# A routing gate worked inside the steps of the sequence mixer in front of it

## Chip, cores and metric

The kernel runs on one core of a Trainium2 chip. The metric is device time of one execution in microseconds (us). Engines are named as in the profile's rows: PE is TensorE, ACT ScalarE, DVE VectorE, POOL GpSimd, SP SyncE.

## What is computed

Two transformer-like blocks on x of 16 sequences x 512 tokens x 128 channels (float32). Block 0 is attention and an expert-choice layer; nothing there changes. Block 1 is a sequence mixer and a token-choice expert layer:

```python
# mixer, x normalized over channels first; residual = its input
uv = x @ in_proj_w + in_proj_b; u, v = uv[..., :D], silu(uv[..., D:])
v = conv3(v)                                   # three taps along time, per channel
h_t = a * h_(t-1) + ssm_b * v_t; y_t = ssm_c * h_t + ssm_d * v_t
out = (u * silu(y)) @ out_proj_w + out_proj_b
x = x + layernorm(out + residual) * ln_w + ln_b
# gate and experts, on layernorm(x), E = 8, the 2 best experts of each token
y = rmsnorm(layernorm(x)); vals, idx = top_k(y @ gate_w.T, 2)
w = softmax(vals)
x = x + layernorm(x) + sum of w * (silu(y @ W1) * (y @ W2)) @ W3 over the 2 experts
```

## The kernel before

Tokens lie on 128 partitions; a sequence is 4 tiles of 128 tokens (TT = 4), 64 tiles in all, kept in `x_all`. The stages follow one another, each a block of five hand-written instruction streams that end in a barrier.

`mixer` handles one sequence per step, skewed over three steps: in step s the streams work on the input side of sequence s (ACT normalizes it to `xn`, PE transposes and multiplies it, ACT takes Silu), on the convolution and scan of s - 1 (DVE: two taps, the scan, the combine; ACT: Silu; DVE: `z`), and on the output side of s - 2 (PE: out product into `psO`; DVE: its statistics; ACT: `hn`; POOL: product with ln_w, sums with ln_b and x_all). Once a step DVE's small chain (L1528 to L1538) turns the statistics of sequences s + 1 and s - 2 into variances, and POOL makes their inverse roots (L1395, a power) and shifts, for which ACT waits. SP loads each sequence two steps ahead, and at the end all constants and matrices of the expert layer (`loads`). The middle steps are a hardware loop, the first four and last four are written out (`skewed`).

`gate` then runs over four groups of 16 tiles (NG = 4, GT = 16). Per group: DVE takes statistics of x_all (`measure`), POOL the inverse roots, DVE writes normalized rows into the table rows (`make`), PE transposes them and makes logits, DVE picks the two best experts, their weights and, with PE's running counts, each token's slot in the expert's list (`route`). Then POOL scatters the rows: per tile two indirect transfers of 128 rows of 548 bytes into `expert_tab` in HBM, at most four in flight, 128 in all (L1723). ACT also scales x_all in place to x + layernorm(x) (L1908), which SP writes to `out`; after the last group DVE makes the tables of counts for the experts, and SP writes padding rows behind each list.

`experts` starts behind the gate's barrier: 72 pairs of tiles are loaded from `expert_tab`, worked through, and added to `out` by POOL.

Of the kernel before, what the change touches and what calls it, by code (L numbers as in the profile page):

```python
# [13 lines left out]
F32 = mybir.dt.float32  # L14
BF16 = mybir.dt.bfloat16
F16 = mybir.dt.float16
I32 = mybir.dt.int32
# [1302 lines left out]
def mixer(nc, x_all, xbuf, ident, win, wout, prm, rows, loads, nb):  # L1320

    with ExitStack() as ctx:
# [13 lines left out]
        waited = sb("waited", [P, 1], F32)  # L1336
# [18 lines left out]
        s_w, s_p, s_set, s_xs, s_hs, s_n, s_r, s_xn, s_tr, s_xT, s_uv, s_vs, s_c0, s_c, s_dv, s_y, s_ys, s_z, s_o, s_open, \  # L1355
            s_bias, s_hn, s_t1, s_x3, s_pre, s_v, s_ahead = (sem(n) for n in (
                "weights", "powers", "set", "x_stats", "h_stats", "chain", "shift", "xn_ready", "turned", "xT_ready", "uv_ready",
                "v_ready", "conv0", "conv", "dv_ready", "y_ready", "silu_y", "z_ready", "out_ready", "residual_in_psum", "bias_parts",
                "hn_ready", "t1_ready", "x3_ready", "prepared", "v_product", "loaded_ahead"))
        s_ld = [sem(f"loaded{n}") for n in range(2)]  # L1360
        CHAIN = 7
# [3 lines left out]
        block = ctx.enter_context(nc.Block())  # L1365

        @block.sync
        def _(sp):
            def load(n, b):
                sp.dma_start(x_all[:, bass.ds(TT * b, TT), :], xbuf[:, bass.ds(TT * b, TT), :]).then_inc(s_ld[n], 16)  # L1370
            for n in range(2):
                load(n, n)
            for dst, src in ((prm_s[:], prm), (win_s[:], win), (wout_s[:], wout)):
                sp.dma_start(dst, src).then_inc(s_w, 16)
            with sp.Fori(0, nb // 2 - 1) as i:
                for n in range(2):
                    sp.wait_ge(s_xs, 2 * i + n + 1)
                    load(n, 2 * i + n + 2)

            for dst, src in loads:  # L1380
                sp.dma_start(dst, src).then_inc(s_ahead, 16)
            sp.wait_ge(s_ahead, 16 * len(loads))

        @block.gpsimd
        def _(pool):
# [3 lines left out]
            pool.wait_ge(s_set, 3)  # L1389
# [8 lines left out]

            factors(-1, 0, TT)

            def step(s, n):
                b = s - 2
                if live(s + 1, nb) or live(b, nb):
# [3 lines left out]
                    if live(b, nb):  # L1407
                        if not isinstance(b, int) or b:
                            pool.wait_ge(s_hn, b)
                            pool.wait_ge(s_x3, b)  # L1410
# [3 lines left out]
                if live(b, nb):  # L1414
# [6 lines left out]
            skewed(pool, nb, step)  # L1421

        @block.tensor
        def _(pe):
            pe.wait_ge(s_w, 16 * (TT + 3))

            def step(s, n):
# [7 lines left out]
                if live(s - 1, nb):  # L1435
# [9 lines left out]
                    i.then_inc(s_open, 1)  # L1445
                if live(s, nb):
# [13 lines left out]
            skewed(pe, nb, step)  # L1460

        @block.scalar
        def _(act):
# [5 lines left out]
            act.activation(decay[:], col(LA), ACT.Exp, scale=-1.0).then_inc(s_set, 1)  # L1469

            def step(s, n):
                m = 1 - n
                if live(s, nb):
# [6 lines left out]
                    i.then_inc(s_xn, 1)  # L1480
                    act.wait_ge(s_tr, s + 1)
# [7 lines left out]
                if live(s, nb):  # L1489
# [5 lines left out]
                    act.activation(c0[n][:], vs[n][:, 1:T + 1], ACT.Identity, bias=col(CB), scale=col(W1)).then_inc(s_c0, 1)  # L1495
                if live(s - 1, nb):
                    b = s - 1
                    act.wait_ge(s_y, b + 1)
# [12 lines left out]
            skewed(act, nb, step)  # L1511

        @block.vector
        def _(dve):
# [29 lines left out]
            dve.wait_ge(s_set, 4)  # L1544
            dve.tensor_scalar(decay[:], decay[:], 1.0, None, ALU.add).then_inc(s_pre, 1)
            dve.wait_ge(s_pre, 1)
            dve.reciprocal(decay[:], decay[:]).then_inc(s_pre, 1)
            dve.tensor_tensor(bc[:], col(SB), col(SC), ALU.mult).then_inc(s_pre, 1)
            dve.wait_ge(s_pre, 3)
            dve.tensor_copy(decayb[:], decay[:].to_broadcast([P, T])).then_inc(s_pre, 1)  # L1550
            dve.wait_ge(s_pre, 4)
# [15 lines left out]

            def step(s, n):
# [14 lines left out]

                tap(0)
                if live(s - 2, nb):
# [6 lines left out]
                if live(s + 1, nb) or live(s - 2, nb):  # L1592
# [5 lines left out]
                    chain(s + 1, 0 if live(s + 1, nb) else TT, 2 * TT if live(s - 2, nb) else TT)  # L1598
                if live(s - 1, nb):
# [3 lines left out]
                    dve.tensor_tensor_scan(hs[m][:], decayb[:], vl[m][:], 0.0, ALU.mult, ALU.add).then_inc(s_c, 1)  # L1603
                    dve.wait_ge(s_c, 3 * b + 3)
                    dve.wait_ge(s_dv, b + 1)
                    dve.scalar_tensor_tensor(out=hs[m][:], in0=hs[m][:], scalar=bc[:, 0:1], in1=dv[m][:], op0=ALU.mult, op1=ALU.add)\
                       .then_inc(s_y, 1)
# [10 lines left out]
            skewed(dve, nb, step)  # L1618


OUT_DMAS = 6
NPAIR = 72
PAIR = 2 * P
CAP = NB * T + PAIR
PADDED = E * CAP + PAIR


def ahead_loads(nc, ctx, nb, gwT, rmsw, W1T, W2T, W3T, cst):

    nt = nb * TT  # L1630
    shapes = dict(gate_w=([P, E], F32), rms_w=([P, 1], F32), iotae=([P, GT, E], F32), w12=([P, E, 2, DE], F32),
                  w3s=([P, len(FC), E, C], F32), tri=([P, P], BF16), ones=([P, P], BF16),
                  iota=([P, P], F32), slotb=([P, GT, E], F32), ids=([P, nt], I32), pad=([P, 2, YP], F32), turns=([P, NPAIR], F32))
    a = {name: ctx.enter_context(nc.sbuf_tensor("ah_" + name, shape, dt)) for name, (shape, dt) in shapes.items()}
    loads = [(a["gate_w"][:], gwT), (a["rms_w"][:], rmsw), (a["iotae"][:], cst["c_iotae"]), (a["w12"][:, :, 0], W1T),
             (a["w12"][:, :, 1], W2T), (a["tri"][:], cst["c_tri"]), (a["ones"][:], cst["c_ones"]), (a["iota"][:], cst["c_iota"][:, 0:P]),
             (a["slotb"][:], cst["c_slotb"]), (a["ids"][:], cst["c_ids"]), (a["pad"][:], cst["c_pad"]), (a["turns"][:], cst["c_turns"])]
    loads += [(a["w3s"][0:w, f], W3T[P * f:P * f + w]) for f, w in enumerate(FC)]
    return a, loads


NG = 4
FLIGHT = 4
GT = NB * TT // NG


def gate(nc, x_all, ident, ahead, emap, rowb, lim, ytab, out, nb):

    nt = nb * TT
    with ExitStack() as ctx:  # L1650
        sb = lambda name, shape, dt=F32: ctx.enter_context(nc.sbuf_tensor("gt_" + name, shape, dt))
        sem = lambda name: ctx.enter_context(nc.semaphore("gt_" + name))
        gws, rmsw, iotae, w12, tri, ones, iota, slotb, ids, pad, turns = (ahead[n] for n in (
            "gate_w", "rms_w", "iotae", "w12", "tri", "ones", "iota", "slotb", "ids", "pad", "turns"))
        rows = sb("table_rows", [P, nt, YP])
        zeros = sb("zeros", [P, C])
        stats = sb("stats", [P, nt, 6])
        a_, b_, mean, minus, var, acc_a, acc_b = (sb(n, [P, nt]) for n in (
            "a", "b", "mean", "minus_mean", "var", "acc_a", "acc_b"))
        vv, rr, mhalf = (sb(n, [P, NG, 2, GT]) for n in ("variances", "roots", "mhalf"))  # L1660
        warm = sb("warm", [P, 1])
# [44 lines left out]
        def _(pool):  # L1706
# [19 lines left out]
            for g in range(NG):  # L1726
                if g + 1 < NG:
                    powers(g + 1)
# [492 lines left out]
```

## Time and profile before

| what | us |
|---|---|
| median of 3 runs (1630.39 to 1641.84) | 1636.04 |
| the profiled execution's own time | 1633.06 |
| its span, first to last instruction | 1630.6 |
| mixer and gate stages, from the trace | 919.6 to 1298.4 |

Times in the profile are us from the start of the span. A row of the timeline gives start, duration, engine, line, instruction, tile written and tiles read, and in brackets the idle time of the engine before it with what ended it. Busy tables give us per engine and, in brackets, instructions. The granted clock is that of TensorE, as a share of full speed.

### The profile page before, as it was taken

To read this page: it belongs to the slowest core of one execution; us is meant where nothing else is said; L and a number is where in the kernel's file an instruction comes from. 1 tells how busy PE (TensorE), PEld (TensorE's weight loads), DVE (VectorE), ACT (ScalarE), POOL (GpSimd) and SP (SyncE) were. 2 spreads that over 40 slices of the span, in tenths; PEclk is the share of its full clock that TensorE was granted. 3 is DMA by queue.
4 is the path that set the end of the run, shared out by engine and by line. 5 is a ranking of instruction groups with operands and counts; after the bars stand their busy time and mean duration, and the time that the engine had idled before them with its cause. 6 is when DMAs were issued, how large, how long until landed. Compare 5 with 4: busy or idle time off the path is not lost. (4 is left out here: it accounts for less than half of the span.)

```text
span 1630.6 us, 31518 instructions
## 1 busy us (share of the span) xinstructions
PE 1099.8 (67%) x9300; PEld 718.8 (44%) x9301; DVE 965.9 (59%) x2372; ACT 788.8 (48%) x1732; POOL 909.9 (56%) x971
## 2 busy tenths in 40 slices
PE   1788888888768888578018066625220099999996
PEld 1333333343323333267008034425220078888885
DVE  2888887888768887467763288857213033333332
ACT  1477776777657777311304076644011045454552
POOL 1456555566436563343015367765777547677776
PEclk7899999999889999755559598865555599999998
DMA  4533333343224442264005311401223134444443
GB/s 104 159 92 87 96 87 88 96 107 96 77 58 106 92 99 77 82 213 146 5 27 129 63 33 33 131 7 52 75 74 109 60 41 66 60 66 62 67 65 38
DMA packets 101238, 131.37 MB, mean 81 GB/s; under 512 B 23442, under 2 KB 72658, under 8 KB 97410
## 3 DMA queue, kind: packets, MB, share of 16 engines
q0 software_dynamic: 40608, 44.17, 16.8%
q1 hardware_dynamic: 52466, 72.62, 14.3%
q10 hardware_dynamic: 8032, 12.93, 2.2%
q8 instruction: 69, 1.13, 0.3%
q14 instruction: 63, 0.52, 0.1%
HBM read 65.79 MB, written 63.33 MB: 79 GB/s over the span
## 5 line engine op out<-in xcount | busy, mean ns | idle before, releaser
L551 DVE TENSOR_REDUCE mx<-psS 128x2 f32<-128x768 f32 (+3 forms) x384 | 387.7, 1041 | 123.9 <-PE psS L442 118.0
L622 ACT ACTIVATE probs<-psE 128x512 f32<-128x512 f32 (+2 forms) x768 | 351.9, 524 | 129.4 <-PE psE L456 126.1
L344 POOL TENSOR_SCALAR_AFFINE_SELECT probs<-probs 128x512 f32<-128x512 f32 x256 | 161.1, 639 | 256.4 <-ACT probs L622 256.3
L2079 POOL DMA_INDIRECT out<-ex_y,ex_xg x144 | 223.7, 1554 | 110.6 <-DVE ex_y L2061 83.2
L456 PE MATMUL psE<-qop,kop 63*128 63x512 bf16 (+3 forms) x1024 | 188.4, 310 | 53.4 <-ACT probs L622 28.0
L468 PE MATMUL psY<-probs,vaug 128*32 128x512 f32 (+3 forms) x2048 | 171.3, 454 | 10.1 <-POOL probs L344 10.1
L1723 POOL DMA_INDIRECT expert_tab<-gt_table_rows,gt_idx x128 | 123.6, 966 | 43.4 <-issue 37.6
L442 PE MATMUL psS<-kop,qop 61*128 61x128 bf16 (+3 forms) x1024 | 142.9, 309 | 0.0
L2061 DVE TENSOR_SCALAR ex_y<-ex_psY,ex_wc 128x128 f32<-128x128 f32 x144 | 43.9, 346 | 152.7 <-DMA out<-ex_y,ex_xg 93.7
L437 PE MATMUL psS<-maskq,spread 64*128 64x128 bf16 (+2 forms) x1536 | 116.5, 226 | 15.3 <-DVE mx L551 15.2
L2010 PE MATMUL ex_psY<-ah_w3s,ex_h 128*128 (+1 forms) x864 | 110.7, 278 | 11.2 <-DVE ex_h L2067 11.1
L2048 DVE TENSOR_TENSOR ex_h<-ex_psG,ex_up 128x512 f32<-128x512 f32 x72 | 49.6, 689 | 113.6 <-PE ex_psG L1996 113.6
L456 PEld LDWEIGHTS psE<-qop,kop 63*128 63x128 bf16 x1024 | 61.9, 95 | 123.3 <-ACT probs L622 87.5
L2010 PEld LDWEIGHTS ex_psY<-ah_w3s,ex_h 128*128 128x128 f32 (+1 forms) x864 | 103.3, 193 | 14.1 <-issue 14.1
L437 PEld LDWEIGHTS psS<-maskq,spread 64*128 64x128 bf16 x1536 | 54.9, 96 | 118.5 <-DVE mx L551 51.6
L2022 ACT ACTIVATE ex_ws<-ah_w 128x704 f32 x72 | 56.9, 790 | 74.0 <-PEq L1650 65.2
L468 PEld LDWEIGHTS psY<-probs,vaug 128*32 128x32 f32 x2048 | 55.0, 112 | 84.0 <-issue 46.9
L1993 PE MATMUL ex_psU<-ex_xT,ex_ws 128*128 128x256 f32 x288 | 76.0, 387 | 1.7 <-ACT ex_xT L2033 1.7
L1856 PE MATMUL gt_psX<-ident,gt_table_rows 128*128 128x128 f32 x64 | 16.9, 430 | 87.2 <-DVE gt_table_rows L1765 87.2
L1996 PE MATMUL ex_psG<-ex_xT,ex_ws 128*128 128x256 f32 x288 | 75.7, 386 | 0.0
L1983 PE MATMUL ex_psX<-ident,ex_xg 128*128 128x128 f32 x144 | 27.9, 276 | 70.7 <-DMA ex_xg<-expert_tab 70.7
L1145 POOL DMA_INDIRECT ec_xg<-norm_tab,idx x16 | 15.5, 969 | 92.1 <-POOLq L898 87.5
(322 smaller groups left out, 2296.7 us busy)
## 6 DMA issues: line engine op xcount, KB each, us to landing
y_scr<-ysb SPq DMA_DIRECT2D x64, 256.0 KB, 2.7
qkv_scr<-parts SPq DMA_DIRECT2D x32, 384.0 KB, 2.6
ex_xg<-expert_tab SPq DMA_DIRECT2D x72, 137.0 KB, 2.1
qop<-qkv_scr POOLq DMA_DIRECT2D x30, 192.0 KB, 4.8
kop<-qkv_scr POOLq DMA_DIRECT2D x30, 192.0 KB, 6.4
pj_num<-y_scr SPq DMA_DIRECT2D x16, 256.0 KB
pj_rec<-rec_scr SPq DMA_DIRECT2D x16, 256.0 KB
x_scr<-x_all ACTq DMA_DIRECT2D x16, 256.0 KB, 3.4
```

Source lines behind the costliest of these rows:

```text
L344: pool.affine_select(diag, diag, [[0, HG], [1, P]], ALU.is_ge, 0.0, base=0, channel_multiplier=-1).then_inc(s_msk, 1)
L437: pe.matmul(out[:, :, P * j + lo:w], spread[rows, lo // HALF], maskq[rows, 0:nh, 0:P - lo], start=(lo == 0), stop=False, skip_group_check= ...
L442: mm = pe.matmul(out[:, h, :], half(qop[n], p, ROW_MAX)[:, hh, P * j:P * j + P], half(kop[n], p, ROW_MAX)[:, hh, 0:w], start=False, stop=( ...
L456: mm = pe.matmul(ring_bank(st, u)[:, W[j] * h:W[j] * h + W[j]], half(kop[m], p, ROW_END)[:, hh, P * j:P * j + P], half(qop[m], p, ROW_END) ...
L468: mm = pe.matmul(psY[32 * h:32 * h + 32, P * k:T], vaug[m_v][:, k, HG * e_v + h, :], probs[e_v % 2][k][:, h, :], start=(k == 0), stop=(k = ...
L551: dve.tensor_reduce(out, src, AX, ALU.max).then_inc(s_su, 1)
L622: act.activation(probs[st % 2][j][:, 2 * p + h0:2 * p + h0 + nh, :].rearrange("p h q -> p (h q)"), ring_bank(st, k)[:, 0:nh * W[j]], ACT.E ...
L1723: pool.indirect_dma_start(ytab, bass.IndirectOffsetOnAxis(ap=idx[:, g, k, t:t + 1], axis=0), rows[:, GT * g + t, :], None).then_inc(s_tab[ ...
L1993: i = pe.matmul(psU[n][:, f], ws[n][:, 0, P * f:P * f + P], xT[n][:], start=True, stop=True)
L1996: i = pe.matmul(psG[n][:, f], ws[n][:, 1, P * f:P * f + P], xT[n][:], start=True, stop=True)
L2010: i = pe.matmul(psY[:, m, a], h[m][0:wd, f, P * a:P * a + P], flat(w3s[0:wd, f, e, :]), start=(f == 0), stop=(f == len(FC) - 1))
L2079: pool.indirect_dma_start(out, bass.IndirectOffsetOnAxis(ap=at, axis=0), y[m][:, a], None, compute_op=ALU.add)\
```

## The change

The gate's block is gone. Its work is done in the mixer's steps, in eight groups of two sequences (NG = 8, GT = 8 tiles), and the mixer's steps, now all written out, run from 0 to 23 in place of 17 (LAST = 2 NG + 7). `group(s, lag)` gives group g at step s = 2 g + lag. So group g has its variances made in step 2g + 4, its rows in 2g + 5, its routing in 2g + 6, and its 16 scatters in 2g + 7 and 2g + 8, eight each.

On POOL the product and the sum at the end of each step (L1416 to L1420) go; on DVE they come at the start of the next step, then the statistics of the finished tiles behind the small chain:

```diff
 # POOL
+            def scatter(g, lo, hi):
+                pool.wait_ge(s_idx, g + 1)
...
+                for j in range(lo, hi):
+                    t, k = j // 2, j % 2
+                    n = 2 * GT * g + j
+                    if n >= FLIGHT:
+                        pool.wait_ge(s_tab[n % FLIGHT], 16 * (n // FLIGHT))
+                    pool.indirect_dma_start(ytab, bass.IndirectOffsetOnAxis(ap=idx[:, g, k, t:t + 1], axis=0),
+                                            trow[:, GT * g + t, :], None).then_inc(s_tab[n % FLIGHT], 16)
...
                     factors(s, 0 if live(s + 1, nb) else TT, 2 * TT if live(b, nb) else TT)
+                halves = [(group(s, 7), 0), (group(s, 8), GT)]
+                for g, lo in halves:
+                    if g is not None:
+                        scatter(g, lo, lo + 3)
                 if live(b, nb):
-                    pool.tensor_tensor(t2[:], x_all[:, bass.ds(TT * b, TT), :], rows_s[:, 2], ALU.add)
-                if live(b, nb):
-                    pool.wait_ge(s_hn, b + 1)
-                    pool.tensor_tensor(t1[:], hn[n][:], rows_s[:, 1], ALU.mult).then_inc(s_t1, 1)
-                    pool.wait_ge(s_t1, b + 1)
-                    pool.tensor_tensor(waited[:], mhalf[:, 0:1], mhalf[:, 0:1], ALU.add)
-                    pool.tensor_tensor(x_all[:, bass.ds(TT * b, TT), :], t1[:], t2[:], ALU.add).then_inc(s_x3, 1)
+                    if b:
+                        pool.wait_ge(s_x3, b)
+                    pool.tensor_tensor(t2[:], x_all[:, TT * b:TT * b + TT, :], rows_s[:, 2], ALU.add).then_inc(s_t2, 1)
+                for g, lo in halves:
+                    if g is not None:
+                        scatter(g, lo + 3, lo + GT)
+                if (g := group(s, 4)) is not None:
+                    pool.wait_ge(s_var, g + 1)
+                    pool.tensor_tensor(rr[:, g], vv[:, g], ghalf[:], ALU.pow).then_inc(s_gp, 1)
 # PE, in step s, at the places told below
+                pe.wait_ge(s_y, b + 1)                              # turn_y(b)
...
+                    k = pe.transpose(psX[:, P * t:P * t + P], trow[:, TT * b + t, 0:C], ident[:])
...
+                if (g := group(s, 5)) is not None:
+                    turn_y(2 * g)
+                    logits(2 * g)
+                    turn_y(2 * g + 1)
+                if (g := group(s, 6)) is not None:
+                    slots(g)
 # ACT, in step s, behind hn of s - 2
+                if (g := group(s, 5)) is not None:
+                    act.wait_ge(s_acc, 3 * g + 3)
...
+                            i = act.activation(trow[:, t, 0:C], x_all[:, t], ACT.Identity, bias=ybias[:, t:t + 1],
+                                               scale=rr[:, g, 1, t - GT * g:t - GT * g + 1])
...
+                    copy_y(2 * g)
+                if (g := group(s, 6)) is not None:
...
+                        i = act.activation(x_all[:, t], x_all[:, t], ACT.Identity, bias=acc_b[:, t:t + 1], scale=acc_a[:, t:t + 1])
 # DVE, in step s
+                r = s - 3
+                if live(r, nb):
+                    dve.wait_ge(s_hn, r + 1)
+                    dve.tensor_tensor(t1[:], hn[1 - n][:], rows_s[:, 1], ALU.mult).then_inc(s_t1, 1)
                 tap(0)
+                if live(r, nb):
+                    dve.wait_ge(s_t1, r + 1)
+                    dve.wait_ge(s_t2, r + 1)
+                    dve.tensor_tensor(x_all[:, TT * r:TT * r + TT, :], t1[:], t2[:], ALU.add).then_inc(s_x3, 1)
...
                     chain(s + 1, 0 if live(s + 1, nb) else TT, 2 * TT if live(s - 2, nb) else TT)
+                if live(r, nb):
...
+                        i = dve.bn_stats(gstats[:, t], x_all[:, t])
...
+                if (g := group(s, 6)) is not None:
+                    route_first(g)
...
                     dve.tensor_tensor_scan(hs[m][:], decayb[:], vl[m][:], 0.0, ALU.mult, ALU.add).then_inc(s_c, 1)
+                if (g := group(s, 5)) is not None:
+                    row_factors(g)
+                if g is None and (g := group(s, 6)) is not None:
+                    route_second(g)
...
+                if (g := group(s, 6)) is not None:
+                    route_weights(g)
+                    route_slots(g)
+                if (g := group(s, 4)) is not None:
+                    measure(g)
```

`turn_y` and the rest stand on PE behind all of the step's older work; `logits(2g + 1)` of step 2g + 6 stands between the out product with what opens `psO`, and the transposes of `xn`. On ACT `copy_y(2g + 1)` follows `xn`, and a Tanh of half the difference of the two best logits, in place of the Exp, stands between c0 and the Silu of y. `row_factors` (three small instructions) waits for POOL's power of its group. The table rows are made by ACT, no longer by DVE. The two scalings of the experts' matrices on ACT, at the gate's start before, come after the last step.

On SP ten small constants are loaded behind the first loads, the experts' matrices right behind x load 5 (now each x load is written out), and the zero rows, the padding, eight output writes (one per group) and the padding rows follow the x loads in that order.

`copy_y` copies a transposed sequence from PSUM, with one buffer in place of two; the transposes of the gate use the mixer's `psX`, and the logits, slots and counts share one PSUM bank. DVE's count tables and SP's padding rows follow the last step as they followed the last group.

## Rows read from the trace of the kernel before

**Rows 1.** Busy time by stage: window, length, then PE, PEld, DVE, ACT, POOL, clock, DMA.
```profile
958.00:1056.00 98.00, 64.79 (x274) 44.17 (x272) 85.87 (x242) 67.89 (x142) 77.43 (x66) 0.84 0.23 73
...
1091.00:1121.00 30.00, 11.37 (x64) 10.85 (x64) 20.14 (x96) 14.09 (x23) 11.46 (x5) 0.50 0.03 10
...
1121.00:1295.00 174.00, 34.58 (x196) 32.65 (x196) 49.21 (x198) 27.49 (x67) 134.54 (x130) 0.50 0.24 82
```

**Rows 2.** Timeline of POOL in the gate (start, duration, instruction).
```profile
1121.04 1.08 POOL L1723 DMA_INDIRECT expert_tab<-gt_table_rows,gt_idx  x1 [4.93 <-DVE gt_idx L1805]
...
1161.42 5.46 POOL L1714 TENSOR_TENSOR gt_roots<-gt_variances,gt_mhalf 128x32 f32<-128x32 f32 x1
...
1293.18 0.95 POOL L1723 DMA_INDIRECT expert_tab<-gt_table_rows,gt_idx  x1 [0.30 <-issue]
```

**Rows 3.** The scatters' own line, with durations, idle time before them and landing.
```profile
L1723 POOL DMA_INDIRECT expert_tab<-gt_table_rows,gt_idx x128: 954/958/1167, 1121.0 to 1293.2; - x128
...
  issue: 37.6, 124
...
DMA to landing us min/median/max: 2.3/2.3/4.9
```

**Rows 4.** Timeline of POOL in three places of the mixer's steps.
```profile
993.31 2.58 POOL L1395 TENSOR_TENSOR mx_nrm_rstd<-mx_nrm_veps,mx_mhalf 128x8 f32<-128x8 f32 x1 [0.96 <-DVE mx_nrm_veps L1538]
...
996.13 1.26 POOL L1413 TENSOR_TENSOR mx_t<-x_all,mx_rows 128x512 f32<-128x512 f32 x1
...
1008.16 1.72 POOL L1420 TENSOR_TENSOR x_all<-mx_t 128x512 f32 x1
```

**Rows 5.** Groups of DVE, 958 to 1056 us: busy, mean ns | idle before.
```profile
L1581 DVE SCALAR_TENSOR_TENSOR mx_c<-mx_vs,mx_prm,mx_c 128x512 f32<-128x512 f32 x11 | 11.2, 1018 | 0.0
...
L1520 DVE BATCH_NORM_STATS2 mx_stats<-x_all 128x6 f32 (+1 forms) x44 | 9.5, 280 | 0.0
...
L1528 DVE TENSOR_TENSOR mx_nrm_a<-mx_stats 128x8 f32<-128x8 f32 x11 | 8.2, 745 | 0.0
```

**Rows 6.** Timeline of DVE: a wide product, then a measure and a routing.
```profile
932.35 0.69 DVE L1558 TENSOR_TENSOR mx_bias_rest<-mx_rows,mx_bias_hi 65x512 f32<-65x512 f32 x1
...
1128.18 0.19 DVE L1748 TENSOR_TENSOR gt_a<-gt_stats 128x16 f32<-128x16 f32 x1
...
1129.40 0.34 DVE L1757 TENSOR_SCALAR gt_variances<-gt_var 128x16 f32<-128x16 f32 x1
...
1132.26 0.29 DVE L1776 TENSOR_REDUCE gt_top<-gt_psL 128x16 f32<-128x128 f32 x1 [2.52 <-PE gt_psL L1865]
...
1139.44 0.18 DVE L1805 CAST gt_idx<-gt_sums 128x32 int32<-128x32 f32 x1
```

**Rows 7.** Timeline of PE and ACT in the gate.
```profile
1106.50 1.09 PE L1856 MATMUL gt_psX<-ident,gt_table_rows 128*128 128x128 f32 x4
...
1107.39 1.71 PE L1865 MATMUL gt_psL<-ah_gate_w,gt_yT 128*128 128x8 f32 x8
...
1107.64 0.60 ACT L1895 ACTIVATE gt_yT<-gt_psX 128x512 f32<-128x512 f32 x1 [1.95 <-PE gt_psX L1856]
...
1115.97 6.25 ACT L1908 ACTIVATE x_all<-x_all,gt_acc_b,gt_acc_a 128x128 f32<-128x128 f32 x16
```

**Rows 8.** Timeline of DVE and of POOL at one moment.
```profile
1234.27 0.76 DVE L1828 TENSOR_TENSOR gt_cmp<-gt_last,ah_iota 128x576 f32<-128x576 f32 x1
1234.69 1.17 POOL L1723 DMA_INDIRECT expert_tab<-gt_table_rows,gt_idx  x1 [0.30 <-issue]
```

**Rows 9.** Timeline of ACT at the gate's start.
```profile
1091.22 1.28 ACT L1897 ACT_TABLE_LOAD   x1 [5.76 <-PEq L1322]
```

**Rows 10.** Timeline of SP at the gate's end.
```profile
1235.28 8.92 SPq L1702 DMA_DIRECT2D expert_tab<-ah_pad  x8
1298.39 3.66 SPq L1965 DMA_DIRECT2D ex_xg<-expert_tab  x4
```

**Rows 11.** Transfers issued: KB each, us to landing.
```profile
ah_w<-W1T SPq DMA_DIRECT2D x1, 1408.0 KB, 6.9
```

More of the change, by code:

```diff
@@ new lines, in mixer @@
+        part = gb("part", [P, E])
+        idx = gb("idx", [P, NG, 2, GT], I32)
+        cnt, cnt2, tiles, last, onesf = (gb(n, [P, E]) for n in ("cnt", "cnt2", "tiles", "last", "onesf"))
+        padrow = gb("padrow", [P, E], I32)
+        full = gb("full", [P, E, NPAIR])
+        cmp, full2 = gb("cmp", [P, NPAIR, E]), gb("full2", [P, NPAIR, E])
+        ef, rel, e7, firsts, empty, rowf, limf = (gb(n, [P, NPAIR]) for n in ("ef", "rel", "e7", "firsts", "empty", "rowf", "limf"))
+        psM = ctx.enter_context(nc.psum_tensor("gt_psM", [P, 4, GT, E], F32))
@@ new lines, in mixer @@
+        psL, psS, psN = [psM[:, 0], psM[:, 1]], psM[:, 2], psM[:, 3, 0]
+        s_c2, s_var, s_gp, s_y, s_gtr, s_yT, s_lr, s_d, s_ex, s_mask, s_slot, s_idx, s_acc, s_base, s_scaled, s_rd, \
+            s_pad, s_out = (gsem(n) for n in (
+                "chain", "variances", "powers", "y_ready", "turned", "yT_ready", "logits_ready", "difference", "tanh_ready",
+                "masks", "slots", "index_ready", "factors", "base_ready", "matrices_scaled", "logits_read",
+                "pad_rows", "output_written"))
@@ L1361, in mixer @@
+        s_tab = [gsem(f"table_written{n}") for n in range(FLIGHT)]
+        LAST = 2 * NG + 7
         CHAIN = 7
@@ L1365, in mixer, with group @@
         block = ctx.enter_context(nc.Block())
+        def group(s, lag):
+            g = (s - lag) // 2
+            return g if (s - lag) % 2 == 0 and 0 <= g < NG else None
         @block.sync
@@ L1598, in step @@
                     chain(s + 1, 0 if live(s + 1, nb) else TT, 2 * TT if live(s - 2, nb) else TT)
+                if live(r, nb):
+                    dve.wait_ge(s_x3, r + 1)
+                    for t in range(TT * r, TT * r + TT):
+                        i = dve.bn_stats(gstats[:, t], x_all[:, t])
+                    if r % 2:
+                        link(i)
+                if (g := group(s, 6)) is not None:
+                    route_first(g)
                 if live(s - 1, nb):
@@ new lines, in step @@
+                if (g := group(s, 6)) is not None:
+                    route_weights(g)
+                    route_slots(g)
+                if (g := group(s, 4)) is not None:
+                    measure(g)
+            for s in range(LAST + 1):
+                if s == 4:
+                    dve.wait_ge(s_ahead, 16 * SMALL)
+                    dve.tensor_scalar(gws[:], gws[:], rmsw[:, 0:1], None, ALU.mult).then_inc(s_scaled, 1)
+                step(s, s % 2)
+            dve.wait_ge(s_slot, NG + 1)
@@ L1829, in _ @@
             dve.tensor_reduce(ef[:], cmp[:], AX, ALU.add)
[L1830 to L1831 removed]
+            link(dve.tensor_tensor(full2[:], cmp[:], row(tiles), ALU.mult))
+            link(dve.tensor_reduce(rel[:], full2[:], AX, ALU.add))
             link(dve.tensor_tensor(rel[:], iota[:, 0:NPAIR], rel[:], ALU.subtract))
@@ L2128, in two_blocks_kernel @@
             ahead, loads = ahead_loads(nc, ctx, nb, gwT, rmsw, W1T, W2T, W3T, cst)
-            mixer(nc, x_all, x_scr, ident, win, wout, prm, rows, loads, nb)
             emap, rowb, lim = (sb(ctx, n, [P, w * NPAIR], I32) for n, w in (("emap", 1), ("rowb", 1), ("lim", 1)))
-            gate(nc, x_all, ident, ahead, emap, rowb, lim, expert_tab, out, nb)
+            mixer(nc, x_all, x_scr, ident, win, wout, prm, rows, ahead, loads, emap, rowb, lim, expert_tab, out, nb)
             experts(nc, ident, ahead, emap, rowb, lim, expert_tab, out, nb)
```

479 lines of the change are left out of this document (209 added, 270 removed).

## The prediction

> **What bounds the kernel now.** Read first the table of busy time by stage. The mixer's steps run as a tight loop: eleven of them fill 98 us, 8.9 us each, with VectorE 88% and GpSimd 79% busy. The gate behind them is another picture: 30 us of start-up with every engine below 70%, then 174 us in which GpSimd is busy 77% and nobody else above 30% [rows 1]. The timeline of GpSimd says what those 174 us are: 128 row scatters (L1723) one after another, the first at 1121.04, the last ending at 1294.13, with two power instructions among them [rows 2]. The pitch of a scatter follows: (1293.18 - 1121.04 - 2 x 5.66) / 127 = 1.27 us, of which 0.96 is the instruction [rows 3] and the rest the gap behind it. Before 124 of the 128 the engine waited for nothing that the profile shows; one lands 2.3 us after issue [rows 3], and four are allowed in flight, 5.1 us, so landings hold up none. So the gate costs what GpSimd's scatters cost, 162 us, plus its start-up, while in the mixer GpSimd is idle a fifth of the time and loses more to work that VectorE could do. The chain of waits that ended last does not reach back over the barrier in front of the experts, whose first load is issued at 1298.39 [rows 10]; so the gate is read from the timeline. The experts' stage (from there to the end) is not touched, and I take it as it is.
>
> **The mark from which I count.** GpSimd's factors of step s (power and shift, L1395) come once per step. Those of step 7 begin at 993.31 [rows 4]. In the changed kernel the first scatters stand right behind them. From there to the end of the last scatter it is now 1294.13 - 993.31 = 300.8 us. What follows that (landing, barrier, experts) and what precedes step 3 stay.
>
> **Steps 3 to 6, before any scatter.** VectorE gets per step the product and the sum of L1416 and L1420, 0.7 us each by its row for a 512-wide product [rows 6], and four statistics of 0.28 that overlap to 0.95 [rows 5]: 2.35 us, 9.4 over four steps. What it gets back: GpSimd's sum holds it up now. L1528 takes 0.75 on average where the same kind of instruction takes 0.19 elsewhere, and L1581 1.02 [rows 5, 6] where one of 576 elements takes 0.76 [rows 8], as both are two-input instructions running against the sum at L1420, itself stretched to 1.72 [rows 4]: about 1.0 per step, -4. The product now waits on VectorE for ScalarE's hn, 0.4 per step, 1.6, with all of VectorE's step queued behind it. Two measures (the small chain that follows the statistics) take 1.56 each on 16 tiles from first to last row [rows 6], 1.4 on 8: 2.8. The routing of group 0 falls in step 6: today's takes 7.4 us from first to last row at 128 elements [rows 6]; at 64 elements some 27 instructions are 0.06 shorter each, 5.6. Last, step 5 puts a new wait in front of TensorE's out product of step 6: ScalarE writes 8 table rows (6.25/16 = 0.39 each, 3.1), copies a transpose (0.6), TensorE transposes twice (1.1 each) and makes logits (0.86 for four) [rows 7]. That is 6.9 us behind hn, of which VectorE fills some 2 with product, tap and sum: 5. Sum 9.4 - 4 + 1.6 + 2.8 + 5.6 + 5 = 20. So step 7's factors come at about 1013. Bounds: 14 if TensorE runs these at its other clock level and routing hides in waits, 26 if nothing does.
>
> **A pair of steps with scatters.** Steps 7 to 17 carry eight scatters each. GpSimd per step: factors 2.82 (start to start of the next instruction), t2 1.3 [rows 4], eight scatters 10.16; every second step the power of a group, 16 values per partition. That size is not in the trace; 8 take 2.58 [rows 4] and 32 take 5.46 [rows 2], so by a straight line 3.5. A pair: 2 x 14.28 + 3.5 = 32.1. To this I add two unknowns. (a) Scatters beside a busy VectorE: the longest of all 128 took 1.17 against 0.96 [rows 3], with a two-input VectorE instruction of 0.76 beside it [rows 8]. Bounds 0 and 0.2 each; I take 0.08, since such instructions fill about a third of VectorE's step: 1.3 a pair. (b) The other engines being late. Count from the end of a power: hn is done at 4.5, ScalarE's rows at 7.6, copy, logits and transposes 10.3, out product (eight products, twice the 1.09 of four [rows 7]) 12.5, then statistics, tap and the small chain, 15.3; GpSimd is ready for it at 14.3 to 14.9. Nearly level: 1.3 a pair with the hops between engines. The even step has routing and measure on VectorE, which end some 3 us before GpSimd wants them; the indices are wanted one step later still. VectorE's work of a pair is 2 x (7.8 [rows 1] + 2.35 - 1.1) + 5.6 + 1.4 + 0.3 = 25.4, inside 35. A pair is 32.1 + 1.3 + 1.3 = 34.7, with 32 and 40 as bounds, the upper one if VectorE's 25.4 is lengthened by each of its new waits (for hn, t2, the power, TensorE).
>
> Queued behind GpSimd's new waits is the next step's work: its wait for the indices holds t2 and the next factors, and the wait for a group's variances holds the factors, for which ScalarE waits. Both sources are ahead by the count above.
>
> **The end.** After step 16: step 17 14.3; step 18 eight scatters and the last power, 13.7; steps 19 to 22 four times 10.16. With five pairs: 5 x 34.7 + 14.3 + 13.7 + 40.6 = 242.1. Group 7's routing, about 15 us after its power, is done while groups 5 and 6 still scatter (30 us); the count tables and pads (8.92 us of issues [rows 10]) and the scaling of the expert matrices lie beside group 7's own 20 us of scatters. If that cover were gone, the scaling is the largest piece, some 5 us. The matrices' loads move on SyncE to step 1, ahead of x loads 6 and later; one lands in 6.9 us [rows 11] and x 6 is read three steps after, so nothing waits. Eight output writes in place of four, all waited for on SyncE far ahead of the last scatter: 0.
>
> **Tanh in place of exp, in the middle of the Silus.** A table load takes 1.28 us, today once for the gate [rows 9]. Whether Tanh shares a table with Silu no row shows: 0 or two loads per group, 16 x 1.28 = 20 us of ScalarE at most. They stand where ScalarE waits for VectorE's maxima and for hs, so most hide; I take 0, and 6 at the other end. The Trainium skill (ScalarE: Activation LUTs, Table sets: the hidden batching unit) lists tanh in the set of exp and in that of sigmoid, and has kernels group calls by set, as each change loads a table. By that rule the loads are there, and the sum would be some 6 us more.
>
> **Sum.** 300.8 - 20 - 242.1 = 38.7 us saved: 1633.06 - 38.7 = 1594.4, forecast as 1595 us. The profiled execution's 1633.06 lies 3 under the median of 1636.04, so the same saving from the median would be 1598.
>
> **Rivals.** *GpSimd alone sets it*: pairs of 32, scatters undisturbed, 14 in steps 3 to 6: 300.8 - 14 - 5 x 32.1 - 68.6 = 57.7, so 1575. For it: its work is known to the instruction; against: (b) above has no slack. *The loop across engines sets it*: pairs at 40, as TensorE's and ScalarE's gate work sits inside the step's own chain: 5 x 5.3 = 26 less saved, 1621. For it: VectorE already 88% busy [rows 1] and every step's chain passes all four engines; against: its busy time in a pair is 25.4. *The table loads count in full* for the chain of the step: 1601 to 1615. *The lock* (other side): VectorE and GpSimd hold each other up, and this now hits the scatters. In each of 11 steps VectorE runs six 512-wide two-input instructions (two taps, scan, combine, product, sum) of 0.7 or more, about 5 us; if each stopped the scatters for its whole length, 55 us: 1650, slower. It decides from 0.44 us per scatter in the 88 mixed ones (39/88). For it: L1528 stands still behind GpSimd's sum [rows 5]; against: the worst scatter lost 0.21 next to a 0.76 instruction [rows 8], and the median stays at 0.96 [rows 3] though the routing of [rows 6] and others ran beside them. The Trainium skill (SBUF — State Buffer, SBUF: two separate sides) has the shared port pair of the two engines as an exclusive lock, held for the whole instruction, with the loser fully blocked. Taken for scatters too, it gives this rival's time; the trace agrees for L1528 and not for the scatters.
>
> **How the numbers follow.** My forecast (1582 to 1608) 0.50; GpSimd alone 0.12; the loop 0.22, half of it past the 1% line; table loads 0.07; the lock 0.09, most of it slower. About 1% is what a measurement here tells from no change, 1620 to 1652. Faster: 0.50 + 0.12 + 0.11 + 0.07 = 0.80; within 1%: 0.11 + 0.02 = 0.13; slower 0.07. The range runs from GpSimd's own time to just past the loop's, 1577 to 1624, leaving out half of the first rival and most of the lock.
>
> **What would show it.** Right: no second stage behind the mixer; scatters from about 1016 to 1256, in eights with t2 between three and five; pairs of about 35 us with GpSimd near 80% busy (the gaps behind scatters are not counted); scatter instructions of 0.96 to 1.05; steps 19 to 22 nothing but scatters. Wrong: GpSimd's factors waiting more than 2 us for the small chain (the loop); scatters of 1.3 and more (the lock); two table loads per group on ScalarE; a wait of SyncE or VectorE on the pads behind the last scatter; x statistics waiting on a load in steps 3 to 5. What would make it wrong altogether is a pair that costs over 42 us.

## The result, and the profile after

The changed kernel takes 1583.38 us (median; 1577.27 to 1584.15) against 1635.76 us of the kernel before measured beside it: ratio 0.9671, 95% interval 0.9629 to 0.9712. The profiled execution took 1583.87 us, its span 1581.9.

The busy time by stage of the changed kernel, with the columns of [rows 1]: steps 7 to 16, then step 17 to the end of the scatters.

```profile
1014.20:1176.75 162.55, 92.49 (x393) 68.19 (x391) 119.31 (x442) 93.68 (x212) 131.56 (x116) 0.64 0.19 64
1176.75:1245.00 68.25, 12.81 (x67) 10.69 (x67) 21.27 (x90) 21.55 (x44) 53.17 (x53) 0.50 0.24 81
```

GpSimd is 81% busy in the steps, the gaps behind its scatters not counted, and VectorE 73%. Of the 174 us of [rows 1] in which GpSimd scattered and no other engine was above 30% busy, 68 are left, behind the power of step 17. One step of GpSimd with its eight scatters, from its timeline, the power of step 10 to that of step 11 (four of the scatters left out):

```profile
1061.89 1.67 POOL L1479 TENSOR_TENSOR mx_nrm_rstd<-mx_nrm_veps,mx_mhalf 128x8 f32<-128x8 f32 x1
1063.64 0.20 POOL L1481 TENSOR_TENSOR mx_nrm_shift<-mx_nrm_minus_mean,mx_nrm_rstd 128x8 f32<-128x8 f32 x1
1064.36 1.05 POOL L1493 DMA_INDIRECT expert_tab<-gt_table_rows,gt_idx  x1 [0.52 <-issue]
...
1066.98 0.96 POOL L1493 DMA_INDIRECT expert_tab<-gt_table_rows,gt_idx  x1 [0.30 <-issue]
1067.97 1.27 POOL L1517 TENSOR_TENSOR mx_t<-x_all,mx_rows 128x512 f32<-128x512 f32 x1
1069.40 0.99 POOL L1493 DMA_INDIRECT expert_tab<-gt_table_rows,gt_idx  x1 [0.16 <-issue]
...
1074.52 0.96 POOL L1493 DMA_INDIRECT expert_tab<-gt_table_rows,gt_idx  x1 [0.30 <-issue]
1075.49 3.41 POOL L1523 TENSOR_TENSOR gt_roots<-gt_variances,gt_mhalf 128x16 f32<-128x16 f32 x1
1079.31 1.63 POOL L1479 TENSOR_TENSOR mx_nrm_rstd<-mx_nrm_veps,mx_mhalf 128x8 f32<-128x8 f32 x1 [0.40 <-DVE mx_nrm_veps L1718]
```

Three scatters, t2 (the sum of x_all and the bias row, L1517), five scatters, the group's power, next step. GpSimd waits 0.40 us in this step. The power of 8 values takes 1.63 to 1.67 us; in [rows 4] it was 2.58.

The scatters' own line, which answers to [rows 3]:

```profile
L1493 POOL DMA_INDIRECT expert_tab<-gt_table_rows,gt_idx x128: 955/962/1792, 1016.7 to 1243.7; - x128
...
  issue: 37.2, 120
...
DMA to landing us min/median/max: 2.3/2.4/5.7
```

The median scatter is unchanged, the longest is now 1.79 us in place of 1.17.

Where the time went, counted from the same mark as the forecast: steps 3 to 6 are 16.9 us longer than before (step 7's power at 1014.22; the stages ahead of the mixer, which nobody touched, ended 4.0 us later in this execution, so 1010.2 against 993.31); steps 7 to 16 take 162.5 us; from step 17's power (1176.75) to the end of the last scatter it is 67.9. That is 300.8 - 16.9 - 162.5 - 67.9 = 53.5 us saved in the edited part. The untouched stages took 4.0 longer ahead of it and 1.0 in the experts, and the step to the experts' first load is 0.2 shorter: 48.7, the fall of the span from 1630.6 to 1581.9.

### The profile page after: what moved, and what is told of

Same layout as the page of the kernel before. It is cut to its first block and busy times, and to the rows that moved or that the text cites. A ratio compares the mean times of both kernels' runs of the same rounds, so it can differ in the third digit from the quotient of the medians.

```text
span 1581.9 us, 31381 instructions
## 1 busy us (share of the span) xinstructions
PE 1114.9 (70%) x9304; PEld 727.3 (46%) x9305; DVE 977.0 (62%) x2480; ACT 811.9 (51%) x1797; POOL 864.7 (55%) x927
## 5 line engine op out<-in xcount | busy, mean ns | idle before, releaser
L456 PE MATMUL psE<-qop,kop 63*128 63x512 bf16 (+3 forms) x1024 | 190.2, 313 | 52.7 <-ACT probs L622 29.2
L468 PE MATMUL psY<-probs,vaug 128*32 128x512 f32 (+3 forms) x2048 | 174.5, 461 | 9.7 <-POOL probs L344 9.7
L1493 POOL DMA_INDIRECT expert_tab<-gt_table_rows,gt_idx x128 | 132.7, 1036 | 39.8 <-issue 37.2
L2055 ACT ACTIVATE ex_wc<-ex_xg 128x2 f32 x72 | 14.7, 205 | 105.8 <-PE ex_psX L2006 92.7
L2050 ACT ACTIVATE ex_up<-ex_psU 128x512 f32<-128x512 f32 x72 | 43.0, 597 | 47.8 <-PE ex_psU L2016 30.9
L1145 POOL DMA_INDIRECT ec_xg<-norm_tab,idx x16 | 15.5, 972 | 93.3 <-POOLq L898 88.7
```

The lines of the kernel that those rows point to most:

```text
L456: mm = pe.matmul(ring_bank(st, u)[:, W[j] * h:W[j] * h + W[j]], half(kop[m], p, ROW_END)[:, hh, P * j:P * j + P], half(qop[m], p, ROW_END) ...
L468: mm = pe.matmul(psY[32 * h:32 * h + 32, P * k:T], vaug[m_v][:, k, HG * e_v + h, :], probs[e_v % 2][k][:, h, :], start=(k == 0), stop=(k = ...
L1493: pool.indirect_dma_start(ytab, bass.IndirectOffsetOnAxis(ap=idx[:, g, k, t:t + 1], axis=0), trow[:, GT * g + t, :], None).then_inc(s_tab[ ...
```

## The experiments

All times and ratios are against the kernel before on the same chip. The last three columns are read from each profile's timeline of GpSimd: from the power of step 7 to that of step 17, a fifth of it (one pair of steps), and GpSimd's waits for VectorE and ScalarE in a pair.

| kernel | us | ratio, 95% interval | steps 7 to 16 | a pair | waits |
|---|---|---|---|---|---|
| changed | 1583.38 | 0.9671 (0.9629 to 0.9712) | 162.5 | 32.5 | 0.9 |
| scan first | 1573.99 | 0.9648 (0.9621 to 0.9675) | 160.3 | 32.1 | 0.2 |
| residual on GpSimd | 1602.5 | 0.9811 (0.9787 to 0.9834) | 183.5 | 36.7 | 0.5 |
| extra sum on GpSimd | 1594.26 | 0.9751 (0.9720 to 0.9781) | 174.4 | 34.9 | 0.7 |
| t2 on VectorE | 1573.93 | 0.9643 (0.9620 to 0.9665) | 157.6 | 31.5 | 1.8 |
| scatters behind the steps | 1697.81 | 1.0381 (1.0336 to 1.0427) | 158.3 | 31.7 | not the bound |
| Exp for Tanh | 1582.56 | 0.9678 (0.9645 to 0.9712) | 162.4 | 32.5 | 0.8 |
| transposes late | 1579.33 | 0.9636 (0.9572 to 0.9701) | 161.3 | 32.3 | 0.0 |
| late, and t2 on VectorE | 1564.17 | 0.9552 (0.9505 to 0.9600) | 151.0 | 30.2 | 0.9 |
| late, scatters behind | 1680.43 | 1.0269 (1.0203 to 1.0334) | 148.3 | 29.7 | not the bound |
| late, t2, scan first | 1564.11 | 0.9562 (0.9517 to 0.9608) | 146.0 | 29.2 | 0.2 |

The stages ahead of the mixer ended at moments up to 11 us apart in these executions, so differences of a few us are read from the pair, not from the medians.

**Is GpSimd the bound of a step?** Work added to it, work put back on it, and work taken off it. First an unread sum of 512 elements in steps 7 to 17:

```diff
+                if 7 <= s <= 17:
+                    pool.tensor_tensor(spare[:], rows_s[:, 0], rows_s[:, 2], ALU.add)
```

> The changed kernel with one added 512-wide sum on GpSimd into a tile that nobody reads, in each of steps 7 to 17. Theory (GpSimd's sum): its 1.3 to 1.5 us count in full, 11 x 1.4 = 15 us, pairs of 35.3, 1598 us. Rival (the loop sets the pair, GpSimd has room): 0 to 4 us more.

The pair grew by 2.4 us. The two sums take 2.5 a pair start to start, so 94% of them counted.

Then the residual product and sum (t1, x3) back from VectorE to GpSimd, behind the second part of the scatters:

```diff
-                    dve.tensor_tensor(t1[:], hn[1 - n][:], rows_s[:, 1], ALU.mult).then_inc(s_t1, 1)
...
-                    dve.tensor_tensor(x_all[:, TT * r:TT * r + TT, :], t1[:], t2[:], ALU.add).then_inc(s_x3, 1)
...
+                    pool.tensor_tensor(t1[:], hn[s % 2][:], rows_s[:, 1], ALU.mult).then_inc(s_t1, 1)
...
+                    pool.tensor_tensor(x_all[:, TT * b:TT * b + TT, :], t1[:], t2[:], ALU.add).then_inc(s_x3, 1)
```

> The changed kernel, with the residual product and sum back on GpSimd, behind the second part of a step's scatters. Theory (GpSimd's sum): 1.3 and 1.3 to 1.7 us more in each of steps 7 to 18, 12 x 2.8 = 34 us, pairs of about 38, 1610 to 1618 us. Rival (loop): VectorE has 1.4 us less per step, pairs of 31 to 32.5, 1575 to 1585 us.

The two take 5.2 us a pair on GpSimd and lengthen it by 4.2, and the kernel by some 20 us: less than expected, yet nothing like the rival's gain. Now the other way, t2 off GpSimd:

```diff
-                    pool.tensor_tensor(t2[:], x_all[:, TT * b:TT * b + TT, :], rows_s[:, 2], ALU.add).then_inc(s_t2, 1)
...
+                    dve.tensor_tensor(t2[:], x_all[:, TT * r:TT * r + TT, :], rows_s[:, 2], ALU.add).then_inc(s_t2, 1)
                     dve.wait_ge(s_hn, r + 1)
```

> The changed kernel with the sum of x and the bias row (t2) moved from GpSimd to VectorE, ahead of the residual product. Theory (GpSimd's sum): 1.45 us less in each of 12 steps, 17 us, as long as no other engine is next: pairs of 29.5 to 30.5, 1566 to 1572 us. Rival (loop): VectorE gets 0.7 us more per step, 1585 to 1592 us.

Neither: 2.9 us a pair came off GpSimd and the pair lost 1.0. GpSimd's waits doubled to 1.8, its power in odd steps rose to 2.54, and its scatters with their gaps by 0.6 a pair. Upwards GpSimd's work counts nearly in full, downwards a third of it, though VectorE got t2 in the same move: another floor lies just below.

**Where is the other floor?** All scatters out of the steps:

```diff
-                        scatter(g, lo, lo + 3)
...
-                        scatter(g, lo + 3, lo + GT)
...
+            for g in range(NG):
+                scatter(g, 0, 2 * GT)
```

> The changed kernel with all 128 scatters taken out of the steps and put behind the last step, one after another; all else of the gate stays in the steps. Theory (scatters on GpSimd set the pair, the other engines need some 28 to 29 us): step 7 to step 17 in about 142 us in place of 162.5, and 88 more scatters of 1.27 behind the steps, about 1675 us, slower than the kernel before. Rival (the loop sets the pair with or without scatters): pairs stay at 32, about 1695 us. Third case (the scatters hold up the others much more than their own time): pairs of 24 to 26, 1655 us or less.

The rival's number came. Without a single scatter the pair is 31.7 us, only 0.9 less than with sixteen of them. So spreading the scatters makes them almost free (putting them behind the steps costs 114 us), but it is not they that make a step of 8.9 us into one of 16: the gate's work on the other engines does. How it does differs between the two steps of a pair. In this run's busy table, with the columns of [rows 1], stand an odd step (9) and the even one behind it:

```profile
1046.60:1062.47 15.87, 11.61 (x43) 8.46 (x41) 8.68 (x33) 9.14 (x22) 3.68 (x3) 0.51 0.06 17
1062.47:1078.55 16.08, 9.20 (x44) 6.67 (x44) 15.12 (x62) 10.73 (x24) 6.45 (x4) 0.71 0.06 18
```

In the even step, which has the routing and the measure, VectorE is busy 94% of the time: there its own work is the floor. In the odd step it is busy 55%, and a wait fills much of the rest. That wait, VectorE's largest from step 7 to step 17 in this run (line waited for: us, times, longest), is that of the output statistics, which start as the out product ends:

```profile
DVE mx_stats L1847 <- issue: 31.0, 5, 6.2
```

And TensorE's timeline shows what stands ahead of the out product (L1564) that they read:

```profile
1053.23 1.12 PE L1532 MATMUL mx_psX<-ident,gt_table_rows 128*128 128x128 f32 x4 [3.36 <-ACT gt_table_rows L1671]
1055.25 1.88 PE L1543 MATMUL gt_psM<-ah_gate_w,gt_yT 128*128 128x8 f32 x8 [0.90 <-ACT gt_yT L1619]
1056.98 1.09 PE L1532 MATMUL mx_psX<-ident,gt_table_rows 128*128 128x128 f32 x4
1057.87 1.91 PE L1564 MATMUL mx_psO<-mx_wout,mx_z 128*128 128x128 f32 x8
```

The input of the out product, z, had been ready on VectorE since 1051.09, by the timeline of that engine:

```profile
1050.34 0.75 DVE L1888 SCALAR_TENSOR_TENSOR mx_z<-mx_psU,mx_prm,mx_ys 128x512 f32<-128x512 f32 x1 [0.32 <-issue]
```

So in the odd step the out product stood 6.8 us behind transposes and logits that wait for ScalarE.

**The transposes moved behind the out product.** They and the logits go to the next step, and ScalarE's first copy with them:

```diff
                 if (g := group(s, 6)) is not None:
+                    turn_y(2 * g)
+                    logits(2 * g)
+                    turn_y(2 * g + 1)
                     logits(2 * g + 1)
...
-                if (g := group(s, 5)) is not None:
-                    turn_y(2 * g)
-                    logits(2 * g)
-                    turn_y(2 * g + 1)
```

First with the scatters behind the steps, to see the loop alone:

> The late transposes, with all 128 scatters behind the last step as in the run before. What is left in the steps is the loop across the engines. Theory (the out product behind the transposes sets the loop's 31.7 us a pair): pairs of 25 to 27, step 7 to step 17 in 125 to 137 us, about 1665 us. Rival (ScalarE's or VectorE's own work sets the loop): pairs stay above 30, 1690 us.

The floor fell from 31.7 to 29.7 only, between the two. The statistics wait no longer. In their place VectorE waits elsewhere, for the logits, with the scan queued behind the routing:

```profile
DVE gt_top L1777 <- PE gt_psM L1543: 24.8, 5, 5.6
```

Four fifths of the wait moved on to the next reader of TensorE: the odd steps now take 9.9 us and the even ones 19.8, where both took 15.8. The work went into the even step, in which VectorE had next to nothing to spare. Then the same move in the changed kernel itself:

> The changed kernel, with TensorE's transposes of the table rows and the logits of a group moved from the end of the odd step to the next step, behind the out product and the residual's products; ScalarE's copies move with them, behind its normalised x. Theory (two floors nearly level: GpSimd's own instructions with its gaps, 31.4 us a pair, and the loop across the engines, 31.7, because the out product queues behind the transposes): the loop's floor falls, GpSimd's stays; pairs of 31.3 to 31.6 in place of 32.3, and 5 us less in steps 3 to 6: 1570 to 1576 us. Rival (the transposes do not matter to the loop, or now hold up ScalarE): 1583 us or more.

The pair is 32.3, so the loop's lower floor brings almost nothing while GpSimd's work stands: no power of steps 8 to 17 waits any more, and the waits of 0.9 us a pair are gone, but GpSimd's own instructions became longer, the powers by 0.3 us a pair and the scatters by 0.5. Steps 3 to 6 became 2.8 us shorter, not 5.

**Both floors lowered.**

> The same with the sum of x and the bias row (t2) on VectorE as well. Theory (two floors): both are lowered now, so the 1.47 us of t2 count in full, pairs of 28.5 to 29.5, 1550 to 1560 us. Rival (GpSimd is not the bound at all, or another engine is just below): as with t2 moved alone, 1570 to 1575 us.

2.3 us a pair less than the changed kernel, 0.7 above the expected range, as are the 1564 us by 4. And with the scan moved ahead of the routing, so that it no longer waits for the logits:

> The late transposes, t2 on VectorE, and the scan right behind the small chain. Theory: GpSimd sets the pair with its own instructions, so a scan beside its power costs where GpSimd waits for the chain (0.8 us each) and nothing where it comes late: 0 to 4 us more than without the scan's move. Rival (the earlier scan helps the loop): up to 5 us less.

The rival's case: the pair falls by another 1.0, to 29.2, with 0.2 us of waits left, so GpSimd's sum is the bound again. In the whole time the last two are equal (intervals 0.9505 to 0.9600 and 0.9517 to 0.9608); both lie about 1% under the changed kernel.

**Why GpSimd's power became shorter.** In the kernel before, VectorE's two-input scan starts within 0.2 us of the power; in the changed kernel four one-input statistics come between. The scan beside the power of 993.31 [rows 4], from the timeline of the kernel before:

```profile
993.22 1.23 DVE L1603 TENSOR_TENSOR_SCAN mx_hs<-mx_decayb,mx_vl 128x512 f32<-128x512 f32 x1
```

VectorE beside and behind the power of 1061.89 above, in the changed kernel:

```profile
1061.46 0.86 DVE L1865 BATCH_NORM_STATS2 gt_stats<-x_all 128x6 f32<-128x128 f32 x4
...
1064.32 1.29 DVE L1874 TENSOR_TENSOR_SCAN mx_hs<-mx_decayb,mx_vl 128x512 f32<-128x512 f32 x1
```

First the scan put back, in the changed kernel:

```diff
+                    dve.tensor_tensor_scan(hs[m][:], decayb[:], vl[m][:], 0.0, ALU.mult, ALU.add).then_inc(s_c, 1)
                 if live(r, nb):
                     dve.wait_ge(s_x3, r + 1)
...
-                    dve.tensor_tensor_scan(hs[m][:], decayb[:], vl[m][:], 0.0, ALU.mult, ALU.add).then_inc(s_c, 1)
```

> The changed kernel, with VectorE's scan put back right behind the small chain, ahead of the four statistics of the residual sum and of the first half of routing. Theory (GpSimd's own instructions set the pair of steps, and its power of 8 values is short in the changed kernel because the two-input scan no longer starts beside it): the power goes from 1.65 us back to about 2.5 in the steps from 7 on, a pair of steps from 32.5 to 34.3, the whole to about 1593 us (+10). Rival 1 (the loop across the engines sets the pair): the power may lengthen, the pair does not, 1580 to 1584 us. Rival 2 (the power is short for another reason): it stays at 1.65 us and the time at 1583.

The power did lengthen where GpSimd waits for the chain in this run, step 7 and the even steps, and only there. Two of its rows, step 10 and step 11:

```profile
1051.67 2.27 POOL L1479 TENSOR_TENSOR mx_nrm_rstd<-mx_nrm_veps,mx_mhalf 128x8 f32<-128x8 f32 x1 [0.15 <-DVE mx_nrm_veps L1718]
1069.24 1.63 POOL L1479 TENSOR_TENSOR mx_nrm_rstd<-mx_nrm_veps,mx_mhalf 128x8 f32<-128x8 f32 x1
```

In the odd steps from 9 on GpSimd comes late, from its scatters and the group's power, and the scan is over by then: 1.63. In a pair the powers took 0.8 us more and GpSimd's waits 0.7 less (0.2 in place of 0.9); the group's power and the scatters came out 0.5 shorter together. The pair was 0.5 shorter, not 1.8 longer. So my price for it fell: the mechanism was there, the 10 us were not. Then the reverse, in the kernel before, with the statistics of x put between chain and scan:

```diff
+                if live(s + 2, nb):
+                    x_stats(s + 2, n)
                 if live(s - 1, nb):
                     b = s - 1
...
                     dve.tensor_tensor_scan(hs[m][:], decayb[:], vl[m][:], 0.0, ALU.mult, ALU.add).then_inc(s_c, 1)
```

> The kernel before, with the statistics of x (one input) put between the small chain and the scan. Theory (the scan beside it holds GpSimd's power): the power falls from 2.5 to about 1.65 us in the mixer; the time changes by 0 to -12 us, as GpSimd waits for VectorE in each step. Rival (the power is short in the changed kernel for another reason): it stays at 2.4 to 2.6 us.

Its power and t2 of one step from GpSimd's timeline, and VectorE's instructions beside and behind it:

```profile
1007.62 1.65 POOL L1395 TENSOR_TENSOR mx_nrm_rstd<-mx_nrm_veps,mx_mhalf 128x8 f32<-128x8 f32 x1 [1.56 <-DVE mx_nrm_veps L1538]
...
1009.58 1.26 POOL L1413 TENSOR_TENSOR mx_t<-x_all,mx_rows 128x512 f32<-128x512 f32 x1
```

```profile
1007.62 0.87 DVE L1520 BATCH_NORM_STATS2 mx_stats<-x_all 128x6 f32 x4
1008.41 1.21 DVE L1605 TENSOR_TENSOR_SCAN mx_hs<-mx_decayb,mx_vl 128x512 f32<-128x512 f32 x1
1009.65 1.73 DVE L1608 SCALAR_TENSOR_TENSOR mx_hs<-mx_hs,mx_bc,mx_dv 128x512 f32<-128x512 f32 x1
```

1.65 us, with nothing but the neighbour changed: shown. The steps grew from 8.9 to 10.2 us all the same (ratio 1.009, 1.0058 to 1.0121), against the expected gain. Two reasons can be read from the rows: the scan stands 0.8 us behind the power's start, and the product behind it, 0.75 us long in the kernel before, now falls beside GpSimd's t2 and takes 1.73. That they are all of it was not tested.

**The residual on VectorE alone**, in the kernel before, the gate left behind the mixer:

```diff
-                    pool.tensor_tensor(t1[:], hn[n][:], rows_s[:, 1], ALU.mult).then_inc(s_t1, 1)
...
-                    pool.tensor_tensor(x_all[:, bass.ds(TT * b, TT), :], t1[:], t2[:], ALU.add).then_inc(s_x3, 1)
...
+                dve.tensor_tensor(t1[:], hn[n][:], rows_s[:, 1], ALU.mult).then_inc(s_t1, 1)
...
+                dve.tensor_tensor(x_all[:, bass.ds(TT * r, TT), :], t1[:], t2[:], ALU.add).then_inc(s_x3, 1)
```

> The kernel before with the residual product and sum on VectorE at the place that the change gives them, the gate left behind the mixer. Theory: VectorE, 88% busy in a step of 8.9 us, gets 1.4 us more and loses 1.1 of delays; GpSimd's 2.8 us less bring nothing by themselves: 1630 to 1640 us. Rival (this part alone carries the gain): 2 us a step less, 1605 to 1612 us.

1631.37 us, ratio 0.9978 (0.9954 to 1.0002): nothing by itself. The same part is worth some 20 us inside the changed kernel, where GpSimd's freed time has scatters to take it.

**Table loads.**

```diff
-                    act.activation(th[:], d[:], ACT.Tanh, scale=0.5).then_inc(s_ex, 1)
+                    act.activation(th[:], d[:], ACT.Exp, scale=0.5).then_inc(s_ex, 1)
```

> The changed kernel with Exp in place of Tanh in the gate's weights; the two mixing weights of a row are then not those of the softmax, all else is computed. Theory: Tanh shares a table with Silu here, Exp does not, so two table loads of 1.28 us per group come into the steps, 16 in all, 20 us of ScalarE; as GpSimd sets the pair most of it hides: 1583 to 1587 us. Rival (ScalarE's part of the chain counts in full): 1598 to 1604 us.

ScalarE's groups in the kernel with Exp:

```profile
L1656 ACT ACT_TABLE_LOAD x7 | 9.0, 1283 | 0.1
L1662 ACT ACT_TABLE_LOAD x6 | 7.7, 1283 | 0.1
```

The changed kernel with Tanh has none on these lines. The 13 loads of Exp, 16.7 us of ScalarE, leave the pair at 32.5: hidden altogether.

## Why the prediction was right, and where a step missed

**Steps 3 to 6**: +16.9 us, forecast 20 within 14 to 26. From power to power the four are 0.9, 2.0, 6.9 and 7.1 us longer than before. The third of them, from step 5's power to step 6's, holds the new wait in front of the out product:

```profile
998.15 1.65 POOL L1479 TENSOR_TENSOR mx_nrm_rstd<-mx_nrm_veps,mx_mhalf 128x8 f32<-128x8 f32 x1 [11.76 <-DVE mx_nrm_veps L1718]
```

In the run with the late transposes this stretch takes 9.4 us in place of 15.5, so the wait is worth 6.1, a little more than the 5 set down for it; 3.3 of them come back in the next stretch, where the transposes then stand. What came out too high is the cost of VectorE's added work: the forecast's terms for the other three stretches add up to 13.6, and 10.0 were measured.

**A pair of steps**: this is the step of the forecast that missed, 34.7 against 32.5, five times, 11 of the 14.8 us by which the edited part saved more than forecast. By its terms, each measured from start to start without the waits:

| term of a pair | forecast | changed |
|---|---|---|
| factors, twice | 5.64 | 4.73 |
| t2, twice | 2.6 | 2.89 |
| sixteen scatters, lengthening included | 21.6 | 20.7 |
| power of a group | 3.5 | 3.23 |
| the other engines late | 1.3 | 0.92 |

Two terms carry it. The factors were priced at the 2.82 us of a loop in which the scan ran beside every power; the bare power is 1.65, and of the 0.9 us between, half came back as a gap of 0.5 in front of the first scatter, which the price lacked. In steps 15 and 16 the power has only 4 values, 1.0 us, which takes another 0.2 off the mean pair. The scatters were priced at 1.27 plus 0.08; the lengthening is there, the mean of the 80 in steps 7 to 16 being 1.06 against 0.96, some 1.5 us a pair where 1.3 were set down. But the scatter ahead of t2 and the one ahead of a power have next to no gap behind them, which the pitch of [rows 2] had in it, and that takes 1.2 us off again. The straight line for the group's power, 3.5, was 0.3 too high.

The reason given for the sum, that GpSimd's instructions set the pair and the other engines are nearly level, is what the runs show: added work counts by 94%, and the loop across the engines has its own floor at 31.7. Part (b) put that chain at 15.3 us a step, counted for the step with the transposes; without scatters that step takes 15.9. What the forecast did not see is that the even step, 15.7 on average there, has a floor of its own in VectorE's work: the routing and the measure were to end some 3 us before GpSimd wants them, and the measure ends 0.7 to 3.5 us before. "Nearly level" also explains what I would not have forecast: taking work off GpSimd alone is worth a third of it.

**The end**: 67.9 against 68.6, nothing but scatters from step 19 on, and the first load of the experts 4.1 us behind the last scatter, 4.3 before: pads, matrices and output writes are hidden, as costed.

**The rivals.** *GpSimd alone* came closest in the pair (32.1 against 32.5) and in the whole edited part (57.7 us saved, against 53.5 measured and the forecast's 38.7). In part that is luck: it left out the waits and the lengthening of the scatters, and its dear powers and full gaps made up for them. *The loop* at 40 us a pair: not so, its floor is 31.7. *The table loads*: none, and 13 of them cost nothing. The prediction had taken the list of table sets in the Trainium skill (ScalarE: Activation LUTs, Table sets: the hidden batching unit) to mean that Tanh between the Silus changes the set; the trace shows no load there for Tanh, and loads for Exp.

*The lock*: 0.10 us per scatter, 80 x 0.10 = 8 us in all, far from the 0.44 from which it decides. But nine of the 80 took 1.3 us and more, up to 1.79, and the rows say which. Two of them, from the timelines of both engines, each below the VectorE instruction that is under way when it starts:

```profile
1021.89 0.69 DVE L1847 TENSOR_TENSOR x_all<-mx_t 128x512 f32<-128x512 f32 x1 [1.59 <-POOL mx_t L1517]
1021.95 1.50 POOL L1493 DMA_INDIRECT expert_tab<-gt_table_rows,gt_idx  x1 [0.17 <-issue]
1031.91 1.22 DVE L1874 TENSOR_TENSOR_SCAN mx_hs<-mx_decayb,mx_vl 128x512 f32<-128x512 f32 x1
1032.20 1.79 POOL L1493 DMA_INDIRECT expert_tab<-gt_table_rows,gt_idx  x1 [0.52 <-issue]
```

Of the 80, 29 start while a 512-wide two-input instruction of VectorE is under way; their mean is 1.23 us, and all 18 that took 1.1 or more are among them. The other 51 have a mean of 0.96, also the 18 of them during which such an instruction starts. So a scatter can lose most of what is left of an instruction that began before it, as with the 0.83 lost of 0.93 left of the scan above; not always, as one that starts 0.04 us behind a scan loses 0.09. To an instruction that begins later it loses next to nothing. The Trainium skill's exclusive lock (SBUF — State Buffer, SBUF: two separate sides) agrees with the power beside the scan and with the scatters that start second. It does not agree with the scatters that start first, as VectorE's product of 0.69 us keeps that length beside one. What the rival had wrong is that every two-input instruction stops a scatter for its whole length.

## What to carry to other kernels

An instruction's time read from a loop in which its engine waits for another holds what that neighbour does at the same moment; look for a row of the same instruction without the neighbour before you multiply it. A serial stream moved into another loop's idle time is nearly free until that engine's sum meets the loop's own floor; after that only lowering both pays, and each floor is measured by taking the other's work out, and for each step by itself, as two steps of a pair can have different ones. Work put at the end of an engine's step is ahead of the next step's first instruction: ask which of the two is waited for.

## What the runs showed of the hardware that I had not expected

- A power of 8 values on GpSimd takes 1.65 us without VectorE's scan beside it and 2.4 to 2.58 with the scan of 1.22 us starting within 0.2 us of it; one-input statistics beside it do not hold it up.
- A scatter issued by GpSimd takes 1.23 us on average when it starts during a 512-wide two-input instruction of VectorE, and 0.96 when that instruction starts during the scatter.
- VectorE is held up too: in the changed kernel an 8-element sum on VectorE, 0.17 us long in the run with the scatters behind the steps, took 1.85 and ended with GpSimd's t2 (the t2 row of 1067.97 above):

```profile
1067.42 1.85 DVE L1803 TENSOR_TENSOR gt_msum<-gt_part,gt_msum 128x8 bf16<-128x8 f32 x1
```

- The granted clock of TensorE fell from 0.84 in the steps before [rows 1] to 0.64 in steps 7 to 16, where it is busy 57% of the time in place of 66%: of its two levels, 1.2 and 2.4 GHz, it spends more time at the lower. In the run with the scatters behind the steps four transposes take 1.12 us in the rows above and four others 0.64 at another place. What this adds to the loop's floor was not isolated.
